# Last layer: GpSimd's output sum placed ahead of the chain of quantisation bounds

**Trace summary.** How to read it: one execution, slowest core, us unless ns; L and a number is a source line. 1 busy time by engine, 2 the same in 40 slices (tenths; PEclk the granted TensorE clock), 3 DMA queues, 4 the chain that set the end, 5 groups by cost and what they waited for, 6 DMA issues and landing times. The chain is left out here.

```text
span 1764.6 us, 37315 instructions
## 1 busy us (share of the span) xinstructions
PE 1340.7 (76%) x11430; PEld 1068.1 (61%) x11461; DVE 1496.3 (85%) x4194; ACT 1138.9 (65%) x2399; POOL 639.5 (36%) x1094
## 2 busy tenths in 40 slices
PE   4799999999999999999999962323321005888996
PEld 3578888888888988888898752000000003666664
DVE  6778888888888888888888745999998998999995
ACT  3567777777777777777777642433334004999997
POOL 3333343434334343433433223000000004777885
PEclk8999999999999999999999996555555557999999
DMA  6454544545454454545444212222210003232221
GB/s 178 118 148 120 158 129 135 148 117 154 119 156 129 135 149 118 155 120 152 129 141 129 75 25 84 52 61 60 61 32 3 0 0 102 75 95 90 90 85 43
DMA packets 322941, 179.55 MB, mean 102 GB/s; under 512 B 93793, under 2 KB 318193, under 8 KB 322802
## 3 DMA queue, kind: packets, MB, share of 16 engines
q1 hardware_dynamic: 322802, 178.07, 36.1%
HBM read 122.91 MB, written 50.33 MB: 98 GB/s over the span
## 5 line engine op out<-in xcount | busy, mean ns | idle before, releaser
L1033 DVE TENSOR_REDUCE nmax<-s 128x2 f32<-128x512 f32 x512 | 328.2, 684 | 7.2 <-PE s L467 3.6
L740 ACT ACTIVATE pts<-s 128x512 f32<-128x512 f32 x512 | 278.6, 603 | 47.8 <-PE s L484 47.7
L1147 POOL TENSOR_TENSOR r<-rl 128x512 f32<-128x512 f32 x128 | 133.4, 1042 | 190.5 <-DVE r2l L1002 108.5
L467 PE MATMUL s<-kst,qst 96*128 96x256 bf16 x1024 | 163.6, 275 | 17.8 <-DMA qst<-q_parts_dram 9.8
L484 PE MATMUL s<-qst,kst 128*128 128x256 bf16 x1024 | 157.5, 275 | 5.9 <-ACT pts L740 5.0
L1425 PE MATMUL gate<-diag,one 128*128 128x512 f16 x35 | 21.3, 608 | 171.7 <-DVE left L1516 171.7
L567 PE MATMUL wb<-x2l,wfcT 128*128 128x256 f32 x512 | 143.6, 302 | 0.7 <-ACT dd L792 0.7
L770 ACT ACTIVATE rl<-wb,fscl 128x256 f32<-128x256 f32 x256 | 109.6, 492 | 46.1 <-PE wb L571 46.1
L568 PE MATMUL wb<-x2h,wfcT 128*128 128x256 f32 x512 | 132.7, 281 | 0.0
L433 PE MATMUL wb<-wprT,r2l 128*128 128x256 f32 x512 | 129.6, 292 | 2.8 <-DVE r2l L1002 2.8
L1541 DVE SCALAR_TENSOR_TENSOR hop<-iota,path,steps 32x256 f32<-32x256 f32 x255 | 120.7, 473 | 12.3 <-DMA steps<-step 3.4
(11 more groups left out here) (304 smaller groups left out, 4548.4 us busy)
## 6 DMA issues: line engine op xcount, KB each, us to landing
kst<-k_parts_dram SPq DMA_DIRECT2D x384, 64.0 KB, 2.6
qst<-q_parts_dram SPq DMA_DIRECT2D x384, 64.0 KB, 2.4
k_parts_dram<-kp SPq DMA_DIRECT2D x32, 384.0 KB, 5.3
q_parts_dram<-qp SPq DMA_DIRECT2D x32, 384.0 KB, 3.1
xin<-in_x_dram SPq DMA_DIRECT2D x32, 256.0 KB, 3.1
cT_raw<-in_ctx_T_dram SPq DMA_DIRECT2D x32, 256.0 KB, 5.6
xres<-in_x_dram SPq DMA_DIRECT2D x32, 256.0 KB, 4.6
cin<-in_ctx_dram SPq DMA_DIRECT2D x32, 256.0 KB, 4.8
```

Source lines behind the costliest of these rows:

```text
L467: last = pe.matmul(s1[h % 2][:, t, :], qst[b.p][0:MAXROW, h, t * P:t * P + P], kst[b.p][0:MAXROW, h, :], start=True, stop=True)
L740: act.activation(pt[h % (2 * HPG)], s2[h % 2][:], ACT.Exp).then_inc(e["expd"], 1)
L1033: v.tensor_reduce(nmax[:, T * h:T * h + T], s1[h % 2][:], AX.X, ALU.max, negate=True)\
L1147: pool.tensor_tensor(r2[:], rl[:, k % 2], rl[:, k % 2], ALU.mult)\
```

**Old kernel.**

| what | before |
|---|---|
| median of 3 runs | 1768.37 us |
| the profiled execution: time / span | 1766.41 / 1764.6 us |
| stretch 1640 to 1720 us, busy: DVE / ACT / PE / POOL | 77.26 / 77.85 / 72.30 / 64.47 us |
| start of the product at L1888 in three successive iterations | 1600.23, 1608.76, 1617.29 us |
| ScalarE's yo, hqT(0) in one iteration, start | 1602.32, 1603.35 us |
| GpSimd, steady iterations: xo L1774 / x3b L1766, mean of one | 741 / 734 ns |
| product L1888, 35 times: min / median / max | 160 / 492 / 669 ns |

**Reference program.**

```python
# 32 batches, x (32, 256, 256); two layers of attention/alignment and feed-forward.
x = x + tanh(g_xattn[0]) * attention(layernorm(x), ctx)
x = x + tanh(g_ffn[0]) * ffn_ternary(layernorm(x))
x = x + tanh(g_xattn[1]) * align_dtw(ctx, layernorm(x))
x = x + tanh(g_ffn[1]) * _L1_ffn_ref(layernorm(x), w1, b1, w2, b2)   # the last layer

def act_quant(x):                       # per row
    scale = 127.0 / clip(max(abs(x)), 1e-5)
    return clip(round(x * scale), -128, 127) / scale
def bitlinear(x, w, b):
    return act_quant(rmsnorm(x)) @ weight_quant(w).T + b
h = gelu(bitlinear(x, w1, b1))          # 256 -> 1024
y = bitlinear(h, w2, b2)                # 1024 -> 256
```

**Patch.** In iteration k GpSimd's list was `bounds(k)`, `bias(k+3)`, `output(k-3)`, `inverse_parts(k+2)`. It becomes `output(k-3)`, `bounds(k)`, `bias(k+3)`, `inverse_parts(k+2)`. No operation is added, removed or altered, and the other engines' lists stay as they are.

```diff
             for k in range(FIRST, LAST):
+                if there(k - 3):
+                    output(k - 3)
                 if there(k + 2) or there(k - 1):
                     bounds(k)
                 if there(k + 3):
                     bias(k + 3)
-                if there(k - 3):
-                    output(k - 3)
                 if there(k + 2):
                     inverse_parts(k + 2)
```

**Effect.** Run time stayed within half a per cent, down by 0.36%.

| | before | after |
|---|---|---|
| median | 1768.64 us (8 runs) | 1762.59 us (8 runs) |
| lowest to highest | 1765.04 to 1771.04 | 1758.71 to 1764.6 |
| ratio to before | | 0.9964, 95% interval 0.9956 to 0.9973 |
| profiled execution, span | 1764.6 us | 1762.8 us |
| last phase, from L1918 to the end of the span | 300.03 us | 294.94 us |

The median is 6.05 us lower. The two profiled executions differ by 1.8 us only, because the one of after came to the last phase 3.29 us later (1467.86 against 1464.57 us, in work that the change doesn't touch); the phase itself takes 5.09 us less.

What follows compares the result with a forecast made beforehand. VectorE was taken to set the pace, with a period of 8.53 us. A gain of 0.18 us over 26 iterations, 4.8 us, less 1 us in the last iterations, nets about 4 us: 1764.5 us, range 1759 to 1774.

Steps and rivals of the forecast that it cites:

- the case with 0.37: Whole kernel: the outcome faster by over 0.3%, given a chance of 0.37.
- The main cause: Last layer's steady iterations: GpSimd's output sum holds up VectorE's product q by 0.34 us per iteration (0.50 against 0.16 us).
- The gain per iteration: Last layer's steady iterations: 0.18 us less per iteration, over 26 iterations 4.8 us.
- a cap of 0.28 us by ScalarE's slack: Steady iterations: ScalarE's slack, 0.19 us idle before the first hqT copy plus overlap, caps the gain at 0.28 us.
- The bounds later but in time: Steady iterations: bounds shift about 2 us, to about 1607.4; factors needs them at 1608.45, so VectorE doesn't wait.
- The loss in the last iterations: Last iterations: bounds wait behind the sum, which waits for yo; mostly hidden by TensorE and ScalarE, about 1 us lost.
- the first limit: Steady iterations, at q: bias sum ends near 1608.5 to 1608.9, q at 1608.76, so part of the collision may stay.
- The way to the other side: GpSimd's 1.04 us power operation holds up VectorE's centring and mask; period near 8.8 us, about 1776 us; slower: chance 0.22.

**Why the prediction was right in its direction, and where its sizes were off.**

The prediction was 1764.5 us, in a range of 1759 to 1774 us. Measured were 1762.59 us, against 1768.64 us before: 0.36% faster by the ratio. A change within 0.3% had the greatest chance (0.41); what came was the case with 0.37.

**The main cause: right.** The prediction took it that GpSimd's output sum holds up one small VectorE operation, and it does. The product q (4 columns, two inputs in SBUF, the on-chip memory that both engines read) took 0.50 us in the kernel before, because the second of GpSimd's two 256-column additions of the output sum was running when it started; it ended with that addition. With the sum moved ahead of the bounds (the chain of small GpSimd operations that q's factors wait for) it takes 0.16 us, and the period fell from 8.510 to 8.197 us, mean of 23 iterations. Three kernels show that this meeting is the cause: with a spare GpSimd addition laid over q again, in the kernel after, q took about 0.45 us in every second iteration and the kernel 1766.61 us; with GpSimd's list as before and VectorE's own order changed so that q came behind the sum, q took 0.16 us and the kernel 1761.34 us; and with GpSimd's output sum between the bounds and the bias sum q was free too, but the output sum then met VectorE's variance and mask, which took 1.10 us more per iteration, and the kernel took 1788.29 us.

What the traces show: while a 128x256 fp32 addition runs on GpSimd, a VectorE product with two SBUF inputs or an fp32 tensor-scalar operation (one tensor input and scalars) that starts beside it is held up (0.50 us for 0.16; variance 0.70 for 0.16, mask 1.16 for 0.60); a reduction (0.67 us beside it, 0.69 without), the residual, one of whose two inputs lies in PSUM, where TensorE writes, and the statistics (0.75 us each) go on. The Trainium skill, "SBUF — State Buffer", section "Who interferes with whom", says that a VectorE instruction with two SBUF inputs contends with a GpSimd instruction that reads SBUF, that tensor-scalar operations can contend and reductions on this chip don't, and that one with at most one SBUF input outside the 2-port modes doesn't. For the additions the traces agree, by the durations just named. The same page, section "SBUF: two separate sides", says that whichever of the two starts first has the shared port pair for the whole instruction. For the power operation the trace differs: it ran for 1.04 us, from 1605.63, and the mask, a tensor-scalar operation that started at 1605.96 beside it, took 0.60 us. Why, no run shows.

**The gain per iteration: the step that was mis-sized.** The prediction took 0.18 us for each of 26 iterations, 4.8 us, by two limits that did not hold so tightly. The first was that part of the collision would stay, with GpSimd's bias sum in place of the output sum. The bias sum ended 0.11 us ahead of q, so nothing stayed until iteration 27. The second was a cap of 0.28 us by ScalarE's slack. The starts of ScalarE's output scaling `yo` and of its copy `hqT` moved 0.30 us closer, and the period fell by 0.33 us in a steady iteration, 0.31 us in the mean; afterwards ScalarE had no wait left. Measured are 7.20 us over 23 periods, and 1.12 us more over the next two. Most of these 1.12 us come from a meeting that the prediction didn't have: in before, the bias sum of iterations 27 and 28 held VectorE's variance up (0.70 us for 0.16), and in after it no longer does.

**The bounds later but in time: right.** The bounds were expected about 2 us later and about 1 us ahead of their use. They came 1.2 us ahead of the reciprocal's start in a steady iteration, and VectorE didn't wait for them there.

**The loss in the last iterations: seen, but too small.** The prediction put 1 us on the bounds waiting behind a sum that waits for ScalarE, supposing that TensorE and ScalarE would hide most. VectorE waited 10.9 us for the bounds instead of 2.0, in four of the last iterations, and the stretch from q of iteration 28 to the end grew from 37.08 to 39.76 us, by 2.68 us. With the old order put back from iteration 29 on the stretch took 37.67 us and the kernel 1760.62 us, so the late bounds cost 2.1 us. The other 0.6 us is the first limit above, come true late: the bias sum met q of iteration 28, which took 0.71 us instead of 0.16, in that kernel too.

The two errors have opposite signs: 3.5 us of gain that wasn't counted (8.3 instead of 4.8) and 1.7 us of loss that wasn't (2.7 instead of 1). That the total came within 2 us is in part luck.

**The way to the other side: did not come.** The prediction's rival was that GpSimd's 1.04 us power operation, now beside VectorE's centring and mask, would hold these up and lengthen the period to 8.8 us. It did land beside the second half of the centring and the mask; they took 0.62 and 0.60 us, against 0.62 and 0.61 us before.

**What the sum doesn't cover.** In the profiled pair the last phase took 5.09 us less: -7.20 - 1.12 + 2.68 + 0.55. The last term lies in the first iterations, whose lists the change leaves alone: in after the residual waited 0.56 us for TensorE there. The medians differ by 6.05 us, and the interval of their ratio is 4.8 to 7.8 us, which holds the 5.09 us.

**What to carry to other kernels.**

- An operation of a few columns that takes three times its shortest duration can be a wait in disguise: look at what the other engine was doing when it ended. No idle time and no wait shows it; its least and median durations (160 and 492 ns here) do.
- Lay GpSimd's wide additions beside VectorE's reductions, its statistics, or an operation that has one of its two inputs in PSUM, and not beside products of two SBUF inputs or fp32 tensor-scalar operations. When one is moved, check its new neighbours as well as the old: with the output sum ahead of the bounds the kernel took 1762.59 us, with it just behind them 1788.29 us.
- An order that suits the steady iterations can cost in the last ones, where an operation put ahead of a chain waits for its own input first. Look at the waits and the durations of that stretch by themselves.

**What the runs showed of the hardware that I had not expected.**

- A GpSimd power operation of 4 columns takes 1.04 us, longer than an addition of 256 columns (0.73 us), and holds up none of VectorE's tensor-scalar operations beside it, where the addition cost the variance and the mask 0.54 and 0.56 us. Its length is no measure of the harm.
- A spare addition of 0.61 us, put behind the bias sum so that it meets q, made every second iteration long (periods of 8.49 and 8.21 us in turns). In a long iteration q started 0.17 us behind it and took 0.46 us, in the next 0.45 us behind it and took 0.18 us. The mean of 8.37 us lies about halfway between the periods with and without the collision (8.51 and 8.20 us).
- The hold-up goes the other way too. In after, GpSimd's 2-column copy that started at 1602.40, beside VectorE's fp32 scaling of the hidden rows, took 0.57 us; in the kernel with only VectorE's order changed the same copy took 0.20 us beside the residual. It cost nothing here: GpSimd then waited 0.89 us for yo anyway.
